# The last stage's transfers, each made in two pieces of 112 and 14 partitions

### What is the reference?

```python
h = _L0_tok_ref(x, ...)                      # 32 x 252 tokens, 128 channels
h = h + _L0_attn_ref(_layernorm(h), ...)
...
for e in range(NUM_EXPERTS):                 # _L0_ffn_ref: comb is zero but for the token's top two
    y = gelu(xf @ W1[e] + b1[e]) @ W2[e] + b2[e]
    out = out + comb[:, e:e + 1] * y
h = h + out
```

### What was edited?

Each transfer of the last stage, fetches and stores alike, is issued as two: one for partitions 0 to 111 and one for partitions 112 to 125. The semaphores' counts double to match. Runs of 512 bytes stay runs of 512 bytes.

```diff
+PARTS = (slice(0, 112), slice(112, TT))
...
             def fetch(c, u):
                 for j in range(TOP):
-                    sp.dma_start(comb[u][:, j, :].rearrange("p (t c) -> p t c", t=TPC),
-                                 results[bass.ds(c * CT + j * NTOK, CT), :].rearrange("(t p) c -> p t c", p=TT)
-                                 ).then_inc(s_comb[u], 16)
+                    rows = results[bass.ds(c * CT + j * NTOK, CT), :].rearrange("(t p) c -> p t c", p=TT)
+                    for part in PARTS:
+                        sp.dma_start(comb[u][part, j, :].rearrange("p (t c) -> p t c", t=TPC), rows[part]
+                                     ).then_inc(s_comb[u], 16)
 
             def store(c):
                 sp.wait_ge(s_acc, c + 1)
-                sp.dma_start(out_flat[bass.ds(c * CT, CT), :].rearrange("(k p) c -> p k c", p=TT),
-                             tile_rows(tokens, c)).then_inc(s_out, 16)
+                rows = out_flat[bass.ds(c * CT, CT), :].rearrange("(k p) c -> p k c", p=TT)
+                for part in PARTS:
+                    sp.dma_start(rows[part], tile_rows(tokens, c)[part]).then_inc(s_out, 16)
...
-            sp.wait_ge(s_out, 16 * NC)
+            sp.wait_ge(s_out, 16 * len(PARTS) * NC)
...
-                    act.wait_ge(s_comb[u], 32 * p + 32)
+                    act.wait_ge(s_comb[u], 64 * p + 64)
...
-                    dve.wait_ge(s_comb[u], 32 * p + 32)
+                    dve.wait_ge(s_comb[u], 64 * p + 64)
```

### What did one profiled run look like?

How to read it: one execution, slowest core, us unless ns; L and a number is a source line. 1 busy time by engine, 2 the same in 40 slices (tenths; PEclk the granted TensorE clock), 3 DMA queues, 4 the chain that set the end, 5 groups by cost and what they waited for, 6 DMA issues and landing times.

```text
span 832.8 us, 17462 instructions
## 1 busy us (share of the span) xinstructions
PE 651.9 (78%) x5064; PEld 420.6 (51%) x5065; DVE 650.2 (78%) x1442; ACT 415.7 (50%) x931; POOL 550.4 (66%) x520
## 2 busy tenths in 40 slices
PE   7967478898888898888988776239999999999100
PEld 3544124554455553555544454128878878788100
DVE  4667577899898998999889866518888888888265
ACT  3477435334554345543434321227777777777143
POOL 6378544488788888888888687715767677677300
PEclk9985779999999999999999998559999999999755
DMA  6454100000000000000000060253323333331497
GB/s 188 134 157 140 39 0 1 1 13 17 24 27 27 17 17 20 26 26 27 11 17 27 26 231 23 60 129 87 92 78 92 93 88 86 87 94 39 109 261 225
DMA packets 79303, 59.44 MB, mean 71 GB/s; under 512 B 8639, under 2 KB 73768, under 8 KB 78737
## 3 DMA queue, kind: packets, MB, share of 16 engines
q1 hardware_dynamic: 66800, 41.15, 17.4%
q0 software_dynamic: 10848, 16.81, 6.9%
q10 hardware_dynamic: 1600, 0.81, 0.4%
HBM read 31.80 MB, written 28.30 MB: 72 GB/s over the span
## 4 chain that ended last, share of the span: by engine, by line
PE 51%; DVE 25%; ACT 7%; issue 7%; SPq 3%; POOL 3%; DMA 3%; DVEq 0%; POOLq 0%; ACTq 0%
DVE chan L1326 8%; PE banks L759 6%; DVE qk L1287 5%; PE banks L902 4%; PE banks L886 4%; PE banks L900 4%; PE banks L775 4%; PE banks L887 4%; PE banks L888 4%; PE banks L904 4%; PE banks L776 3%; PE banks L753 3%; PE banks L730 2%; PE banks L876 2%; SPq L509 2%
## 5 line engine op out<-in xcount | busy, mean ns | idle before, releaser
L654 POOL DMA_INDIRECT results<-pool_mem,ids x147 | 153.0, 1041 | 82.4 <-issue 47.0
L626 POOL TENSOR_TENSOR chan<-chan 128x504 f32<-128x504 f32 (+1 forms) x96 | 152.8, 1613 | 22.2 <-DVE chan L1326 19.0
L1326 DVE TENSOR_TENSOR chan<-banks,v 128x819 f32<-128x819 f32 x128 | 127.4, 1004 | 21.8 <-PE banks L776 20.7
L614 POOL DMA_INDIRECT slots<-xrow,idx x96 | 95.1, 991 | 29.8 <-issue 25.6
L775 PE MATMUL banks<-p_hi,head_expand 128*128 128x504 f16 (+1 forms) x256 | 96.0, 376 | 21.5 <-DVE chan L1326 9.5
L1154 ACT ACTIVATE chan<-banks,cols 128x384 f32<-128x384 f32 x196 | 103.7, 580 | 17.8 <-issue 9.2
L1542 DVE SCALAR_TENSOR_TENSOR chan<-chan 128x384 f16<-128x384 f32 x196 | 105.3, 558 | 5.0 <-ACT chan L1161 1.2
L900 PE MATMUL banks<-qk,chan 128*128 x588 | 102.7, 219 | 1.0 <-DVE chan L1542 0.8
L902 PE MATMUL banks<-qk,chan 128*128 x588 | 102.3, 219 | 0.0
L904 PE MATMUL banks<-qk,chan 128*128 x588 | 102.1, 219 | 0.0
L1287 DVE TENSOR_TENSOR qk<-banks,k 128x2520 f32<-128x2520 f32 x32 | 88.6, 2772 | 7.2 <-ACT q_copy L1058 7.2
(11 more groups left out here) (212 smaller groups left out, 1430.4 us busy)
## 6 DMA issues: line engine op xcount, KB each, us to landing
pool_mem<-slots SPq DMA_DIRECT2D x49, 198.0 KB
qk<-results SPq DMA_DIRECT2D x32, 252.0 KB
pool_mem<-in_L_ffn_W_dram SPq DMA_DIRECT2D x16, 256.0 KB, 3.1
w_halves<-pool_mem SPq DMA_DIRECT2D x32, 128.0 KB, 2.1
out_dram<-tokens SPq DMA_DIRECT2D x16, 252.0 KB
qk<-in_x_dram SPq DMA_DIRECT2D x15, 256.0 KB, 4.0
qk<-w_halves SPq DMA_DIRECT2D x1, 3072.0 KB, 11.8
results<-pool_mem,ids POOLq DMA_INDIRECT x147
```

The lines of the kernel that those rows point to most:

```text
L626: G.tensor_tensor(into, into, more, ALU.add).then_inc(s_add, 1)
L654: pool.indirect_dma_start(out=results, out_offset=bass.IndirectOffsetOnAxis(ap=ids[(u - 2) % 4][:, k:k + 1], axis=0), in_=ys[u % 2][:, k, ...
L1326: V.tensor_tensor(view(pv, C, SUB * g, [CT, KS], [1, SUB]), by_key(4 + 2 * (g % 2)), view(v[par], C, LP * b + SUB * t, [1, KS], [1, SUB]), ...
```

### What were the times without the change?

| what | value |
|---|---|
| time, median of three runs | 833.74 us |
| the profiled execution's own time | 834.61 us |
| its span | 832.8 us |
| PE, VectorE, ScalarE, GpSimd busy in the span | 651.9, 650.2, 415.7, 550.4 us |
| SyncE's DMA queue | 66,800 packets, 41.15 MB |
| DMA busy in the last two slices of 40 (20.8 us each) | nine tenths, seven tenths |
| rate in them | 261 and 225 GB/s |

### What was predicted before the run?

The prediction took transfers alone to limit the last stage, its chain of waits running through SyncE's queue; doubled issues would add 12 us over 12 rounds, taken as 9: 833.74 + 9 = 843 us, range 830 to 850.

### Faster or slower?

Change in run time: +1.2%.

With every transfer of the last stage in two pieces the kernel takes 843.33 us (840.97 to 844.86, four runs) beside 833.58 us for the kernel before; the ratio is 1.0115, with a 95% interval of 1.0085 to 1.0146. It is slower, by 1.2%.

The account below looks back on a forecast made before the run.

Parts of the forecast that it names:

- Double the issues at full price, and the chain runs through them: Last stage, SyncE's queue: same bytes and packets but doubled issues, a 14-partition issue costing as much as one of 126.
- 0.64 us an issue, 1.0 us a round, 12 us, cut to 9 us: Last stage's loop: six issues need 3.84 us, 1.0 over today's period, 12 us in 12 rounds; 9 us taken as likeliest.
- Nothing but transfers limits the stage before: Last stage, 800 to 810 us: only transfers limit the kernel, with the DMA engines' share 0.95 at 270 GB/s.
- The chance of 0.2 for faster: Whole kernel: chance 0.2 that the change makes it faster, beside 0.15 for within half a per cent and 0.65 for slower.
- the eight ninths: Last stage, follow-up expectations: pieces spread over 16 engines take eight ninths of the 2.78 us a round took on 14.

### Why was the prediction right, and what it had wrong?

The main cause: SyncE, the engine that issues the transfers, became the limit of the last stage. For each of 16 chunks it issues one store and two fetches, twelve of the chunks in a loop. With every transfer in two pieces it issues six times per chunk, each 0.34 us for the issue and some 0.23 us for its address and the gaps, for 28 KB as for 224 KB, and a round of the loop rose from 2.78 to 3.53 us; twelve rounds make 9.0 us of the 9.75 us between the medians. That it is the queue and not the pieces is shown by one run above all: with the same 96 transfers, and only the address work taken away by writing the loop out, a round fell to 3.00 us and the time from 843.33 to 836.14 us. Cutting the transfers in equal halves by tiles cost as much as 112 and 14 partitions (3.54 us a round, 841.25 us), and with both results of a chunk in one fetch, four issues per chunk, the split cost nothing (834.19 us).

- *Double the issues at full price, and the chain runs through them.* This step held. In the loop the pieces of 14 partitions took about as long to issue as those of 112 (0.39 against 0.33 us, 0.34 against 0.32). Before the change a fetch's issue had a median of 0.68 us, twice the least, so SyncE was being held back; after it the median is 0.34 us, and in the twelve rounds SyncE waited for nothing.
- *0.64 us an issue, 1.0 us a round, 12 us, cut to 9 us.* The sum came out, its terms less so. The cut was made because short pieces might issue faster or reuse an address. Neither happened: the short pieces were no faster, and the register work stands in the trace once for each issue of the loop. What was too large was the price of one issue: 0.41 us was read from the first issues of the stage, which have fixed addresses (with the change too their median is 0.42 us, with 0.35 us for the first piece of 112 partitions and 0.52 for the first of 14), and in the loop it is 0.34 us. Six at 0.57 us are 3.4 us, the measured round 3.53 us, and so 0.75 us a round and not 1.0. A price that was too high and a cut for reasons that did not apply offset each other: the mechanism was right, and that the figure was hit within half a microsecond is luck.
- *What stood outside the sum.* The fetches ahead of the loop cost 0.6 us more, and the end from the last round on 1.4 us less; they nearly cancel.
- *Nothing but transfers limits the stage before.* Half right. SyncE was not the limit: three issues need 1.7 us of 2.78, and with two per chunk the kernel took 834.09 us, no less. But neither were the engines, though they showed a share of 0.95 at 270 GB/s: with eight buffers in place of four, the rounds written out and two issues per chunk, they moved 303 GB/s and the kernel took 827.54 us. The likelier reason is the round trip of the four buffers, fetch, sum, store and fetch again, which left about a tenth of that rate unused. It is not shown by itself, since the rounds were written out in the same run; against the address work as the reason stands that two issues from the loop need 1.1 us of the 2.71 us that a round took with four buffers.
- *The chance of 0.2 for faster.* What could have brought it is that the pieces reach more engines. The kernel before shows 518 packets per transfer, 504 of data and 14 more, and the two pieces together 504 and 30; that this means 14 engines before and 16 after is my inference, and no run shows the eight ninths that the expectations work with. What the runs showed in its place: with four issues per chunk and the split a round took 2.79 us (821.91 less 788.45, over 12), without the split 2.71 us, and the time was 834.19 against 834.09 us. With eight buffers the split was worth nothing either (828.91 against 827.54 us), and a packet took 31.1 ns against 27.1. The loss lies where only fetches run: before the first store the split kernel moved 244 GB/s and the other 287, and that part of the stage took 14.7 us against 11.6; the rest took 32.3 and 32.4 us. Whether more engines or the second piece of each transfer does this stays open; no run with eight buffers changes the one without the other.

### What carries over to other kernels?

Before splitting a transfer, count what the issuing queue has to spare in a round: here an issue from a loop took 0.57 us, for 28 KB as for 224 KB, so that six of them, 3.4 us, were more than the 2.78 us that a round had. Fewer and larger issues gave all of the loss back (834.19 us); fixed addresses, at 0.46 to 0.49 us an issue, gave back 7 of the 10 us. That the packets point to 14 of 16 engines was no loss here: the pieces, by the same count on 16, brought 834.19 us beside 834.09 with four buffers and 828.91 beside 827.54 with eight. Test such a split with the queue and the buffers out of the way, and look at the time of a packet as well as at the share.

### What was not expected of the hardware?

The time of a packet grew with the split: with eight buffers and one fetch per chunk it was 27.1 ns in one piece, and 31.1 ns in pieces of 112 and 14 partitions. Fetches alone then moved 244 GB/s and not 287; with stores among them it was 290 to 301 GB/s and 303. And a share of 0.95 to 1.01 of 16 engines was shown by transfers that, by my reading of their 14 added packets, use only 14 of them. One packet at a time, 14 engines could not show more than 0.875 (14 of 16) and 16 not more than 1.00, and the pieces even reached 1.20, so packets overlap in time. The share gave no sign of idle engines; the only sign, if it is one, was in the count of packets.
